# The last second product in an else branch, two banks for second products, and H turned earlier from tile 32

**Profiler page.** How to read it: one execution, slowest core, us unless ns; L and a number is a source line. 1 busy time by engine, 2 the same in 40 slices (tenths; PEclk the granted TensorE clock), 3 DMA queues, 4 the chain that set the end, 5 groups by cost and what they waited for, 6 DMA issues and landing times.

```text
span 267.3 us, 5433 instructions
## 1 busy us (share of the span) xinstructions
PE 242.9 (91%) x1484; PEld 207.2 (78%) x1484; DVE 166.3 (62%) x621; ACT 147.4 (55%) x307; POOL 166.0 (62%) x165
## 2 busy tenths in 40 slices
PE   1889999999899998998989999999999999999920
PEld 1767768777677776996979998999999999999910
DVE  4559979999796987969755443444454454444410
ACT  3387888988798754442444453454454454445420
POOL 1247888788989546264237754778687565766440
PEclk9999999999999999999999999999999999999975
DMA  6999999999995237275437755889889775877563
GB/s 201 383 390 403 390 364 385 361 318 350 364 351 167 84 93 250 103 147 117 57 39 159 141 98 121 152 163 158 166 135 155 147 134 99 168 142 141 77 82 39
DMA packets 25950, 52.08 MB, mean 195 GB/s; under 512 B 5248, under 2 KB 5376, under 8 KB 25920
## 3 DMA queue, kind: packets, MB, share of 16 engines
q0 software_dynamic: 8304, 19.83, 40.5%
q1 hardware_dynamic: 13008, 23.50, 25.0%
q10 hardware_dynamic: 4608, 8.39, 8.3%
HBM read 33.81 MB, written 17.89 MB: 193 GB/s over the span
## 4 chain that ended last, share of the span: by engine, by line
PE 73%; DVE 8%; DMA 8%; issue 3%; SPq 2%; ACT 2%; POOL 1%; ACTq 1%; POOLq 0%; DVEq 0%
PE S L1358 9%; PE S L1359 9%; PE S L1362 9%; PE PO L1215 8%; PE A L1348 6%; PE S L1204 5%; PE PL L1232 4%; PE PO L1379 3%; PE PO L1383 3%; PE PO L1384 3%; PE PO L1381 3%; PE PO L1380 3%; PE S L1369 3%; DMA out<-X 3%; DMA WGl<-in_wgu 3%
## 5 line engine op out<-in xcount | busy, mean ns | idle before, releaser
L1358 PE MATMUL S<-WGh,XTh 128*128 x144 | 51.7, 359 | 1.4 <-ACT XTh L627 1.4
L1359 PE MATMUL S<-WGl,XTh 128*128 x144 | 48.6, 338 | 0.0
L464 POOL DMA_INDIRECT XG<-x2s,IXG x30 | 29.5, 983 | 17.5 <-ACT YT L648 5.2
L634 ACT ACTIVATE SG<-S 128x192 f32<-128x192 f32 x36 | 11.9, 330 | 50.1 <-PE S L1362 48.3
L531 POOL DMA_INDIRECT out<-YT,IXI x19 | 30.3, 1594 | 14.7 <-ACT YT L648 4.8
L1093 DVE TENSOR_TENSOR H<-SG,S 128x192 f32<-128x192 f32 x36 | 12.7, 353 | 37.6 <-ACT SG L634 31.1
L422 POOL TENSOR_TENSOR rs<-mv,CS 128x1 f32<-128x1 f32 x32 | 19.4, 605 | 24.1 <-DVE mv L742 24.0
L1215 PE MATMUL PO<-CX,PT 128*128 128x512 f32 x64 | 31.3, 611 | 0.1
L1362 PE MATMUL S<-WGh,XTl 128*128 x144 | 31.0, 336 | 0.1
L1204 PE MATMUL S<-CT,XLT 128*128 128x256 f32 x128 | 30.3, 379 | 0.0
L1086 DVE TENSOR_TENSOR XTl<-A,XTh 128x512 fp32r<-128x512 f32 x37 | 25.5, 689 | 7.1 <-ACT XTh L627 6.2
(11 more groups left out here) (178 smaller groups left out, 548.1 us busy)
## 6 DMA issues: line engine op xcount, KB each, us to landing
WGl<-in_wgu SPq DMA_DIRECT2D x24, 256.0 KB, 6.2
X<-in_x SPq DMA_DIRECT2D x16, 256.0 KB, 5.6
CT<-in_ctxt SPq DMA_DIRECT2D x8, 512.0 KB, 6.4
CX<-in_ctxn SPq DMA_DIRECT2D x8, 512.0 KB, 5.9
out<-X ACTq DMA_DIRECT2D x16, 256.0 KB, 5.4
x2s<-Y ACTq DMA_DIRECT2D x16, 256.0 KB, 5.2
WD1l<-in_wd SPq DMA_DIRECT2D x8, 256.0 KB, 6.2
WS<-in_wd SPq DMA_DIRECT2D x6, 256.0 KB, 5.6
```

The lines of the kernel that those rows point to most:

```text
L464: pool.indirect_dma_start(out=XG[:, xg(j), :], out_offset=None, in_=rows, in_offset=bass.IndirectOffsetOnAxis(ap=at, axis=0))\
L1358: pe.matmul(o, XTh[:, j % 2, c, :], WGh[:, bass.ds(e, 1), c, :], start=(c == 0), stop=False)
L1359: pe.matmul(o, XTh[:, j % 2, c, :], WGl[:, bass.ds(e, 1), c, :], start=False, stop=False)
```

**Starting point.**

| what | before |
|---|---|
| median of 3 runs | 268.28 us (267.39 to 268.42) |
| the profiled execution's own time | 269.14 us |
| its span | 267.3 us |
| TensorE matmul busy | 242.9 us (91%) |
| VectorE / ScalarE / GpSimd busy | 166.3 / 147.4 / 166.0 us |
| granted TensorE clock, mean | 0.982 |
| share of TensorE in the chain that ended last | 73% |
| start of the last tile's second product, of its eviction, of its scatter | 256.10 / 257.56 / 259.19 us |

**Reference program.**

```python
x = x + tanh(g_xattn) * xattn(layernorm(x), ctx, mask)     # 8 x 256 rows of 512
xt = layernorm(x).reshape(2048, 512)
probs = softmax(xt @ w_router.T)                           # 8 experts
top_v, top_i = top_k(probs, 2); top_v /= top_v.sum(-1)     # comb: weight of each expert
g, u = xt @ w_gate[e].T, xt @ w_up[e].T                    # 192 wide
out = sum over e of comb[:, e] * ((silu(g) * u) @ w_down[e].T)
x = x + tanh(g_ffn) * out
```

**Modification.** Second products of even tiles go to the bank PO and those of odd tiles to the bank A1, which the router's part used before. A second product waits for the eviction of the second product two tiles back. From tile 32 on, H is turned between the fourth and the fifth matmul of the second product of the tile before, and ScalarE copies it ahead of that tile's eviction. The last second product and the last eviction stand in the else branch of the tile's own test of `live`. GpSimd waits for a tile's eviction after the waits for earlier scatters, not before them. The queue of VectorE's side work is filled at another place in the program.

```diff
--- before.py
+++ after.py
@@ -188,6 +188,7 @@
 
         A0, A1, S0, S1, PO, PL, PC, PTB = [pb(n) for n in ("A0", "A1", "S0", "S1", "PO", "PL", "PC", "PTB")]
         SC = [S0, S1]
+        YP = [PO, A1]
 
         ioh = PTB[:, 128:256]
         iop = PTB[:, 256:288].rearrange("p (i k e) -> p i k e", i=2, k=2)
@@ -520,13 +521,13 @@
                         odds(6)
                     if j == 2:
                         odds(7)
-                    pool.wait_ge(s_y, j + 1)
                     if j >= 2:
                         landed(j - 2)
                     if j == NE:
                         landed(j - 1)
                     elif j:
                         fence(j)
+                    pool.wait_ge(s_y, j + 1)
                     to = IXE[:, j:j + 1] if j < NE else IXI[:, j - NE:j - NE + 1]
                     pool.indirect_dma_start(out=out, out_offset=bass.IndirectOffsetOnAxis(ap=to, axis=0),
                                             in_=yt(j), in_offset=None, compute_op=ALU.add)\
@@ -645,7 +646,7 @@
                 act.wait_ge(s_cj, j + 1)
                 if j >= NB:
                     act.wait_ge(s_add[j % NB], 16 * (j // NB))
-                act.activation(yt(j), PO[:, :], ACT.Copy, scale=cj[:, j % 4:j % 4 + 1])\
+                act.activation(yt(j), YP[j % 2][:, :], ACT.Copy, scale=cj[:, j % 4:j % 4 + 1])\
                     .then_inc(s_y, 1)
 
             xln(0)
@@ -694,18 +695,24 @@
                         xhi(j + 1)
                     if j < 2:
                         ev2(14 + j)
+                    if j >= NF:
+                        hhi(j)
                     if j >= 1:
                         yev(j - 1)
-                    hhi(j)
+                    if j < NF:
+                        hhi(j)
                     if j == 7:
                         act.wait_ge(s_ejp, 1)
                         act.wait_ge(s_er, 1)
                         act.activation(EJ[:, NE:NT, :],
                                        PL[:, 64:64 + (NT - NE) * E].rearrange("p (j e) -> p j e", e=E), ACT.Copy,
                                        scale=GB[:, 8:9]).then_inc(s_ej, 1)
-            for j in range(NF, NT + 1):
-                with act.If(live == j):
-                    yev(j - 1)
+                if j >= NF:
+                    with act.Else():
+                        with act.If(live == j):
+                            yev(j - 1)
+            with act.If(live == NT):
+                yev(NT - 1)
 
 
         @block.vector
@@ -1148,11 +1155,14 @@
             for _ in x2(15):
                 pass
             xlo(0)
-            side.append(taken())
+            side += [taken(),
+                     top2(6),
+                     slots(5),
+                     coefs(5),
+                     braid(slots(6), queue(top2(7), coefs(6), coefs(7))),
+                     braid(slots(7), left()),
+                     last_tiles()]
             steps(7)
-            side += [top2(6), slots(5), coefs(5),
-                     braid(slots(6), queue(top2(7), coefs(6), coefs(7))),
-                     braid(slots(7), left()), last_tiles()]
             live = None
             for j in range(NT):
                 with lives(dve, live, j):
@@ -1369,10 +1379,13 @@
                     m = pe.transpose(o[:, 128 * c:128 * c + 128], H[:, j % 2, 128 * c:128 * c + 128], ident)
                 m.then_inc(s_th, 1)
 
-            def down(j, e):
-                o = PO[:, :]
-                if j:
-                    pe.wait_ge(s_y, j)
+            def down(j, e, turned=None):
+
+                o = YP[j % 2][:, :]
+                if j >= 2:
+                    pe.wait_ge(s_y, j - 1)
+                elif j:
+                    pe.wait_ge(s_y2t, NTK)
                 else:
                     pe.wait_ge(s_x2, NTK)
                 pe.wait_ge(s_hh, j + 1)
@@ -1381,6 +1394,8 @@
                 pe.matmul(o, HTh[:, j % 2, 1, :], WD2[:, bass.ds(e, 1), :], start=False, stop=False)
                 pe.wait_ge(s_hl, j + 1)
                 pe.matmul(o, HTl[:, j % 2, 0, :], WD1h[:, bass.ds(e, 1), :], start=False, stop=False)
+                if turned is not None:
+                    th(turned)
                 pe.matmul(o, HTl[:, j % 2, 1, :], WD2[:, bass.ds(e, 1), :], start=False, stop=True)\
                     .then_inc(s_dn, 1)
 
@@ -1424,19 +1439,25 @@
                         own.update(experts(NE + i, ERL, i))
                     if j == AHEAD + NT - NF:
                         live = tiles_of(pe)
-                    if j >= 1:
+                    if j >= NF:
+                        down(j - 1, own[j - 1], j)
+                    elif j:
                         down(j - 1, own[j - 1])
                     if j == 2:
                         rt(15)
                     if j == 6:
                         last_rows()
-                    th(j)
+                    if j < NF:
+                        th(j)
                     if j == 0:
                         cum(5)
                         tab(4)
-            for j in range(NF, NT + 1):
-                with pe.If(live == j):
-                    down(j - 1, own[j - 1])
+                if j >= NF:
+                    with pe.Else():
+                        with pe.If(live == j):
+                            down(j - 1, own[j - 1])
+            with pe.If(live == NT):
+                down(NT - 1, own[NT - 1])
 
 
 def _consts():
```

**After the run.** The edit hardly moved the run time (-0.42%).

The changed kernel takes 266.78 us, the median of 20 runs (265.34 to 270.98). The kernel before, run beside it, takes 267.71 us (20 runs). The ratio is 0.9958 with a 95% interval of 0.9940 to 0.9977: the change is faster by 1.1 us (0.6 to 1.6 us). The ratio goes by fast runs alone: two of the 20 runs of the change (269.85 and 270.98 us) fell in a slower state. The two medians differ by 0.93 us, which lies in that interval.

What follows compares the result with a forecast made beforehand. TensorE was taken to set the pace up to the last live tile, leaving only tile 35's tail to shorten. An earlier copy, fewer tests and an earlier fence sum to 1.2 us: 268.28 to 267.05 us, range 266.2 to 268.2 us.

Steps and rivals of the forecast that it cites:

- The sum: Whole run: the tail of tile 35 gets 1.2 us shorter, 268.28 to 267.05 us.
- Nothing waits in the steady part: From about tile 6 TensorE sets the pace; no second product waits for its PSUM bank before the end.
- The feared jumps over else branches: Tiles 32 to 35: jumps and earlier turning of H might cost TensorE 0.4 us a tile, 1.6 us together, giving 268.7 us.
- GpSimd's own bound: Tile 34's scatter starts near 256.1 us and takes 1.55 us, plus 0.3 us, before the last scatter can start.
- Copy and walk as two slices that add: Ahead of the last product: copy of H 0.6 us sooner, then 0.82 us behind it cut to 0.2 to 0.3 us.
- A second bank with nothing to give: Second products: none waits for its PSUM bank before the end, so a second bank gains nothing there.
- 0.1 us for GpSimd's order: Last scatter: with the fence ahead of the wait, its 0.94 us behind the eviction's end shrinks by 0.1 us.
- The landing and the end behind it stay: Behind the last scatter's start: the landing of its data and the end after it stay as they were.

**Why the prediction was right in its sum, and wrong in four of its steps.**

The main cause of the measured outcome (266.78 against 267.71 us, ratio 0.9958) is the shorter tail behind the last tile, and two parts of the change make it. Before, TensorE's sequencer ran through eight tests of the number of tiles ahead of the last second product (the walk); moving that product into the else branch leaves two. Moving GpSimd's wait for the eviction to the last place let the scatter start 0.28 us instead of 0.94 us behind the eviction where it was moved alone. With these two parts alone the stretch from tile 34's fourth second-product matmul to the end took 12.47 us; it was 13.65 us before and 12.50 us with the whole change.

- **The sum: right.** 1.2 us were forecast, to 267.05 us. The tail fell by 1.15 us in the traces, and the timed gain is 1.1 us (0.6 to 1.6 us). That it came out so close is luck, as two misses further down cancel.
- **Nothing waits in the steady part: right.** The forecast had TensorE setting the pace there. The feared jumps over else branches and the tight turning cost nothing that the rows show: with the whole change, the second products of tiles 31 to 34 followed one another at 3.91 to 3.94 us, against 3.91 to 3.93 us before.
- **GpSimd's own bound: right.** The forecast let the last scatter start no sooner than 1.85 us behind the one before (1.55 us for the scatter and 0.3 us). With the whole change it was 1.86 us, and this bound held the last scatter, a little later than the eviction would have.
- **Copy and walk as two slices that add: wrong as a mechanism, right in size.** The forecast took 0.6 us for an earlier copy of H, and 0.5 to 0.6 us more for the tests saved, which it placed behind the copy. The walk does not begin after the copy; it runs beside it, from 253.6 to 255.9 us, and the later of the two counts. With the turning and copying moved alone, in one bank, the copy ended 0.6 us sooner, counted from tile 34's fourth second-product matmul, and the last product started 0.46 us later, as one of the tests took 902 ns. With the else branch alone, the product started 0.58 us sooner. Only both together gave the 1.17 us: with the whole change but the last product behind the loop again, it started as late as before (2.53 against 2.45 us behind that matmul).
- **A second bank with nothing to give: wrong for the last product, nearly right at the end.** The forecast read the missing waits of the kernel before, where the eviction of tile 34 stood ahead of the copy. The change puts it behind, and with the whole change in one bank the last product waited for it and began 0.47 us later. The end came only some 0.1 us later.
- **0.1 us for GpSimd's order: mis-sized.** The forecast took only the two instructions of the fence (a test that stands between the wait and the scatter) from the 0.94 us, and left the 0.57 us behind that test in place. With the order changed alone, both scatters started 0.69 us sooner and the tail was 0.75 us shorter.
- **"The landing and the end behind it stay": wrong.** That holds while the last scatter starts at least 2.65 us behind the one before it: the end then came 8.05 to 8.18 us behind it, in six kernels. With 1.86 to 2.27 us between them it came 8.33 to 8.75 us behind it, in three kernels, as the transfers of both then ran without a pause. From the last data to the end it stayed at 3.7 us in all nine.

The sum was right because the last two misses cancel, which nothing in the forecast foresaw: the last scatter came 1.79 us sooner instead of 1.24 us, and 0.64 us of it were lost while the data moved. For the same reason the earlier turning and copying, on which half of the forecast rested, leave nothing at the end that the traces show.

What is shown and what is not: the starts are read from one profiled execution a kernel, and the ends are good to some 0.1 us against each other. The new place of VectorE's side work was not run alone; the stretch that it would change shows no difference beyond the 1.2 us by which it varies. The timed ratios of the single parts have intervals of some 0.3% to either side and don't tell the parts from each other. The ratio of the two parts together, 0.9912 (0.9877 to 0.9947), is clear of 1, but its gain is larger than the 1.18 us that the tail shows. How much of the longer landing is the two transfers' contention, and how much their own variation, stays open: with GpSimd's old order in the whole change, the same spacing of 1.86 us gave 8.33 us, not 8.75.

**What to carry to other kernels.**

Where a sequencer walks conditions and an engine also makes data for it, don't add the two: look up when the walk started, and take the later end. A wait belongs directly ahead of the instruction that needs it, behind everything that can be done without it; here that was worth more than the turning and copying that were moved for the same end. When a tail is shortened, follow the gain to the last byte: two transfers that used to have a pause between them can run into each other.

**What the runs showed of the hardware that was not expected.**

- Tests of a register cost TensorE's sequencers very different times: in the walk 68 ns where the test fell into its body, and mostly 200 to 247 ns where it jumped. The sixth of the eight took 338, 437, 442 and 902 ns in the four kernels that have the walk; why is not shown. The Trainium skill, Advanced Engine Details and Errata, section Control Flow Timing, puts a compare-and-branch at about 108 ns. The jumps measured here took at least 200 ns, and the measurement decides.
- A scatter's row on GpSimd is 1.55 us long, but its data were still moving almost 5 us after its start (256.25 to about 261.2 us after the change). The Trainium skill, Perfetto Trace Analysis, section DMA Instruction — SWDGE (GPSIMD), says that the profiled end is that of writing the descriptors, not of the transfer. The windows agree: they show DMA work up to that time.
